# A routing flag asked once instead of every turn, in a fused cross-attention and mixture-of-experts kernel

**Profiler page.** The page is one execution under the profiler, slowest core; times in us unless marked ns, Lnnn a source line. Parts: engine busy times, 40 slices in busy tenths (PEclk is TensorE's granted clock), DMA queues, the critical chain, the costliest instruction groups (busy, mean ns, idle before and its releaser), DMA issues. The chain is left out here.

```text
span 2307.7 us, 32235 instructions
## 1 busy us (share of the span) xinstructions
PE 2178.0 (94%) x10461; PEld 1798.3 (78%) x10461; DVE 1178.6 (51%) x2596; ACT 833.1 (36%) x1353; POOL 422.3 (18%) x391
## 2 busy tenths in 40 slices
PE   6999998889888898888998999999999999999998
PEld 4888887778777787777887888888888888888887
DVE  7888786556555565555654334243333424333341
ACT  3566564344334443434443313132231313223130
POOL 2155544111111111111110020111102020110202
PEclk8999999999999999999999999999999999999999
DMA  4466534353333533344335142233214223321301
GB/s 134 133 239 233 195 106 131 131 173 130 130 130 130 173 130 130 131 139 164 130 118 169 60 133 74 96 100 105 91 60 131 73 95 100 104 91 63 128 28 55
DMA packets 161907, 280.85 MB, mean 122 GB/s; under 512 B 23439, under 2 KB 61647, under 8 KB 161775
## 3 DMA queue, kind: packets, MB, share of 16 engines
q1 hardware_dynamic: 140164, 227.09, 30.5%
q0 software_dynamic: 18560, 50.63, 6.3%
q10 hardware_dynamic: 3051, 1.73, 0.3%
HBM read 178.39 MB, written 111.64 MB: 126 GB/s over the span
## 5 line engine op out<-in xcount | busy, mean ns | idle before, releaser
L488 PE MATMUL ps_o<-w_hi,xt_hi 128*128 128x512 f32 x1024 | 433.9, 424 | 86.5 <-issue 86.5
L490 PE MATMUL ps_o<-w_hi,xt_lo 128*128 128x512 f32 x1024 | 410.5, 401 | 0.0
L489 PE MATMUL ps_o<-w_lo,xt_hi 128*128 128x512 f32 x1024 | 410.5, 401 | 0.0
L605 ACT ACTIVATE xt_hi<-ps_t 128x512 fp32r<-128x512 f32 x256 | 152.5, 596 | 455.6 <-PE ps_t L465 455.6
L488 PEld LDWEIGHTS ps_o<-w_hi,xt_hi 128*128 128x128 f32 x1024 | 198.9, 194 | 125.4 <-issue 88.7
L741 DVE SCALAR_TENSOR_TENSOR x<-ps_o,gate,x_in 128x512 f32<-128x512 f32 x256 | 191.7, 749 | 192.3 <-PE ps_o L508 192.0
L734 DVE TENSOR_TENSOR xt_lo<-ps_t,xt_hi 128x512 fp32r<-128x512 f32 x256 | 176.8, 691 | 193.7 <-issue 122.0
L1268 DVE TENSOR_TENSOR prod<-ps_a,silu 128x512 f32<-128x512 f32 x128 | 88.5, 692 | 301.8 <-PE ps_a L1119 280.3
L490 PEld LDWEIGHTS ps_o<-w_hi,xt_lo 128*128 128x128 f32 x1024 | 198.5, 194 | 45.4
L1076 POOL DMA_INDIRECT out_x<-new,this_ids x64 | 68.3, 1067 | 873.2 <-DVE new L1279 873.2
L489 PEld LDWEIGHTS ps_o<-w_lo,xt_hi 128*128 128x128 f32 x1024 | 200.2, 196 | 34.9
(11 more groups left out here) (132 smaller groups left out, 3459.0 us busy)
## 6 DMA issues: line engine op xcount, KB each, us to landing
x_in<-in_x SPq DMA_DIRECT2D x64, 1024.0 KB
out_x<-x SPq DMA_DIRECT2D x63, 1024.0 KB, 5.3
c_in<-in_ctx SPq DMA_DIRECT2D x64, 308.0 KB
tok<-tokens_dram SPq DMA_DIRECT2D x64, 256.0 KB, 2.8
o_raw<-in_W_out SPq DMA_DIRECT2D x64, 256.0 KB, 4.5
weights<-in_W SPq DMA_DIRECT2D x16, 512.0 KB, 3.9
weights<-in_V SPq DMA_DIRECT2D x16, 512.0 KB, 5.6
wv_raw<-in_W SPq DMA_DIRECT2D x16, 512.0 KB, 3.8
```

Of the source, the lines that this page charges most:

```text
L488: eng.matmul(ps_o[j][:], xt_hi[j][:, own], w_hi[:, c, :], start=c == 0, stop=False)
L489: eng.matmul(ps_o[j][:], xt_hi[j][:, own], w_lo[:, c, :], start=False, stop=False)
L490: eng.matmul(ps_o[j][:], xt_lo[j][:, own], w_hi[:, c, :], start=False, stop=False)
L605: eng.activation(xt_hi[j][:], ps_t[j][:], ACT.Copy).then_inc(hi_ready, 1)
```

**Starting point.**

- median of three runs: 2312.33 us (2308.57 to 2313.53)
- span of the profiled execution: 2307.7 us
- PE busy: 2178.0 us (94%)
- DVE busy: 1178.6 us (51%)
- ACT busy: 833.1 us (36%)
- POOL busy: 422.3 us (18%)
- ACT's normalisation for the router (L638): x56, the last at 361.5 us
- last projection matmul of the first part (L488): 1212.5 us

**Reference program.**

```python
x = x + jnp.tanh(g_xattn[0]) * _L0_xattn_ref(_layernorm(x), ctx_2048, mask, W_in, b_in, g_res, g_init)
x = x + jnp.tanh(g_ffn[0]) * _L0_ffn_ref(_layernorm(x), router_w, router_b, W, V, W_out)

# in _L0_ffn_ref
CAPACITY = 2 * 2048 * TOP_K // N_EXPERTS            # 1024
top_vals, top_ids = jax.lax.top_k(x_flat @ router_w.T + router_b, TOP_K)
for e in range(N_EXPERTS):
    tok, slot = jnp.nonzero(top_ids == e, size=CAPACITY, fill_value=(N, 0))
    w = probs_pad[tok, slot][:, None]
    xin = x_pad[tok]
    b = xin @ V[e]
    y = (xin @ W[e]) * (b * jax.nn.sigmoid(b)) @ W_out[e]
    out = out.at[tok].add(y * w)
```

**Patch.** Turns 0 to 3 (`ROUTED = 4`) are written out one after the other, with routing and without a flag. The flag is first raised in turn 3 and asked once behind it. If it is 1, turns 4 to 15 run as before, with a flag and two copies in each turn. If it is 0, turns 4 to 14 run in an engine loop whose body is the turn without routing, and turn 15 stands behind it. The counts of the flag's semaphores move with it.

```diff
+        ROUTED = 4
+        def judged(g):
+            return not isinstance(g, int) or g >= ROUTED - 1
         def turns(eng, turn, after, rest=None):
-            turn(0, True, False)
-            turn(1, True, False)
+            for g in range(ROUTED):
+                turn(g, True, False)
             def flagged(body, otherwise):
                 flag = eng.value_load(active[0:1, 0:1], min_val=0, max_val=1)
                 with eng.If(flag > 0):
                     body()
                 with eng.Else():
                     otherwise()
-            with eng.Fori(2, LAST) as g:
-                flagged(lambda: turn(g, True, False), lambda: turn(g, False, False))
-            flagged(lambda: turn(LAST, True, True), lambda: turn(LAST, False, True))
+            def still_open():
+                with eng.Fori(ROUTED, LAST) as g:
+                    flagged(lambda: turn(g, True, False), lambda: turn(g, False, False))
+                flagged(lambda: turn(LAST, True, True), lambda: turn(LAST, False, True))
+            def all_full():
+                with eng.Fori(ROUTED, LAST) as g:
+                    turn(g, False, False)
+                turn(LAST, False, True)
+            flagged(still_open, all_full)
...
-                    if routing and not (isinstance(g, int) and g == 0):
-                        hold(eng, flag_ready, g, passed)
+                    if routing and judged(g):
+                        hold(eng, flag_ready, g - ROUTED + 2, passed)
```

More of the change, by code:

```diff
@@ L832, in raise_flag @@
                     eng.tensor_reduce(least[:], taken[:], AX_X, ALU.min).then_inc(least_ready, 1)
-                    eng.wait_ge(least_ready, g)
+                    eng.wait_ge(least_ready, g - ROUTED + 2)
                     eng.tensor_scalar(active[:], least[:], float(CAPACITY), None, ALU.is_lt).then_inc(flag_ready, 1)
@@ L916, in turn @@
                             if routing:
-                                if t == 1 and k == GROUP - 1 and not (isinstance(g, int) and g == 0):
+                                if t == 1 and k == GROUP - 1 and judged(g):
                                     raise_flag(g)
```

**Outcome.** New time over old: 0.951, so faster.

The changed kernel takes 2198.4 us (median of 4, 2197.55 to 2199.08) against 2311.1 us beside it: a ratio of 0.951, 95% interval 0.9496 to 0.9523, about 113 us less. The span of its profiled execution is 2196.0 us against 2307.7.

The account below looks back on a forecast made before the run. The prediction took TensorE to bound the kernel's first half, with its large idle time at turn starts. It summed 102 + 7 - 8 to about 100 us saved, predicting 2212 us, range 2197 to 2248.

Parts of the forecast that it names:

- Taking flag and jump out of ten turns saves 102 us: Starts of turns 5 to 14: 7.86 us of TensorE's idle time plus 2.30 of slower matmuls, 10.2 us each, 102 saved.
- The loop back stays, and may leave up to 1.7 us a turn; 8 us in all: Turns 5 to 14: VectorE's loop back remains, costing up to 1.7 us a turn, 17 in all; 8 estimated.
- From the 11 us at the entry to turn 4, 7 are saved: Entry to turn 4: flag and jump remain, over more code; 7 of its 11 us counted as saved.
- the loop back is most of the 10.34 us: VectorE's 10.34 us standstill at a turn start: only the jump's 2.86 goes, 29 us saved, about 2283 us; no chance given.
- The way to a slower end: Loop back as dear as now, one jump over two more copies costing every engine 10 us more: about 2322 us; slower 0.02.

**Why the prediction was right in direction and size, and where it failed.**

**The main cause.** VectorE's loop body had become too long for its instruction store. With both copies of the turn it counted about 520 instructions, and each turn start fetched code twice over DMA: 2.8 us behind the loop back and 6.6 us behind the jump to the other copy, with a flag load of 1.2 us between. TensorE can do without VectorE for 2.5 us there; the rest it waited, 7.8 us a turn, and ran 2.4 us a turn slower behind it, part of the time at the lower clock level of 1.2 GHz (granted clock 0.50 in the 3.4 us behind one such gap; 0.93 in the mean of turns 5 to 14, 1.00 after the change). A loop that held the flag, the load and both jumps in every turn, but on VectorE a short copy in place of the one that never runs (about 260 instructions), took 2201.3 us; with the long copy in it, all else equal, 2305.1. So 104 of the 113 us are the length of VectorE's code. It took two fetches in a row to reach TensorE: where a long body looped back without flag and jump, the one fetch took 2.95 us, VectorE stood still for 2.44 us, and TensorE did not wait. Dropping the jump alone, with the body still long in every turn, may thus have been enough as well; one such loop back was seen, and a kernel with one in every turn was not run.

**"Taking flag and jump out of ten turns saves 102 us": the size was right, the reason half right.** Turns 5 to 14 gave 103 us (716 to 613). But flag and jump are not in themselves what cost: with the code short, asking the flag in every turn is hidden altogether. The stall was read as the price of control flow; it was the price of fetching the code behind it. The size held because it was the measured stall, and the whole stall went with the change whatever its cause.

**"The loop back stays, and may leave up to 1.7 us a turn; 8 us in all": this step failed.** The loop back took 0.3 us in the changed kernel, and TensorE's gap in these turns is gone. The 4.21 us that VectorE stood still at one start of a turn in the old kernel were taken as a property of a loop back; behind them lay a loop back of 3.4 us over a body of about 520 instructions, and a flag load of 0.8 us that the change takes away. With the body of 128, nothing is fetched (no instruction packet in 500 us). With a body of five turns and no flag (620 instructions) the loop back took 2.95 us again, and even that left TensorE no wait. ScalarE's loop in the old kernel, about 280 instructions by the same count, showed the same thing in the trace of before: its loop back took 0.26 us.

**"From the 11 us at the entry to turn 4, 7 are saved": about right.** From VectorE's branch at its start to the one at its end the turn went from 71.1 to 63.0 us, 8.1 less; the jump over much more code took 2.8 us, not more than any other.

**What was left out.** About 100 us were forecast, and 113 came. The written-out turns 0 to 3 and the last turn gave 3.4 us (2.5 and 0.9), and the wait for the first tokens of the second part took 2.5 us back (7.2 against 4.7). The sum by the traces: 103.1 for turns 5 to 14, 8.1 for turn 4 and 3.4, less about 2.5, is 112 us, the difference of the two spans being 111.7.

**The rival "the loop back is most of the 10.34 us" was wrong.** It was 2.8 of it. The jump was the larger part, because its fetch queued behind 2.4 MB of stores and loads that the same turn end sets off: with these held back by one tile in the old kernel, the jump took 2.8 us instead of 6.6, the flag load 0.3 instead of 1.2, and the kernel 2253.0 us instead of 2311.8.

**The way to a slower end** (a loop back as dear as before and a long jump that costs 10 us more) did not come about: the loop back became nearly free, and the long jump cost no more than the short ones had.

The Trainium skill's page "Runtime: NRT & Kernel Launch", section "Instruction fetch mechanics", says that most engines, TensorE apart, hold 32 KiB, 512 instructions, and that a taken branch whose target is not among them must wait for a fetch. The traces agree in the main: VectorE's bodies of about 520 and 620 instructions fetched, its bodies of 128 and about 260 and ScalarE's of about 280 did not. But ScalarE's body of 508, in the run with five turns in the loop, fetched too: its loop back took 2.6 us. A count just under 512 was thus not enough, and where between 280 and 508 the limit lies was not tried.

**What to carry to other kernels.**

Count the instructions of a loop body for each engine, with the copies that never run: a rarely taken branch is not free when it pushes the body out of the instruction store, and shortening or moving the unused copy was enough here. An idle time in front of the first work of a loop pass that waits for nothing the profile shows is worth laying beside the instruction packets of the DMA queues. And code fetches share the DMA engines with data: transfers that a loop's end sets off make its jump dearer.

**What the runs showed of the hardware that was not expected.**

- VectorE's loop backs that had to fetch code took 2.75 to 3.5 us. Its jump to the other copy took 6.4 to 6.7 us with 2.4 MB of data under way, and 2.7 to 3.0 us with these transfers held back by one tile (eleven turns each).
- The load of one flag from memory on chip took 0.3 us, and 1.2 us while these transfers ran.
- A loop with a body of 128 VectorE instructions ran ten passes without any instruction packet, and the same branch cost 0.3 us.
- ScalarE's loop back over a body of 508 instructions took 2.6 us, and over one of about 280 it took 0.26.
- The instruction packets came in two sizes: 8 KB on the DMA queue that the profile calls q14, to which VectorE's belonged, and 16 KB on q8. From 500 to 1000 us q8 carried some only where the body was five turns long.
